# A Mamba-style mixer scan laid out by channel instead of by token

### What is the reference?

```python
proj = input_states @ in_proj_w.T                  # gate, x, B, C, dt
xBC = silu(conv(xBC) + conv_b)                     # 4 taps along the tokens
y_intra = einsum(scores, x)                        # scores = (C.B) * exp(cum_i - cum_j) * dt_j
y_inter = einsum(C * exp(cum), previous state)
y = y_intra + y_inter + D * x                      # 128 heads of 64, 8 groups, state 128
g = y * silu(gate)
g = g * rsqrt(mean(g*g over the group) + eps) * norm_w
out = g @ out_w.T
```

### What was edited?

The scan puts channels in the partitions. The scaled x of a head is the stationary operand (64 columns), the head pairs stream past it, and two heads are stacked in the upper and lower half of a bank's partitions, so y comes out by channel and is not transposed. The state product is likewise turned round, in 128-column pieces. The growth factor of a token, which was a per-partition factor, is spread over channels by a matmul with a selection table and an exponential on ScalarE. x is scaled by dt straight from the transpose bank. The factor for the state moves from VectorE to GpSimd, the skip term to ScalarE. The square sums go to bank T and the output product is cut in halves that stand among the other products; the last projection uses bank O and stands behind the first exponents; two of the gates are made with a tanh. The late output weights of a group's first iteration are all split in its first chunk. Projections come in another order. The core of the diff:

```diff
-                def skip(c):
+                def late_x(c):
                     if c == 0:
-                        w.gone("y_in")
-                        w.need("kept", MT + 1)
-                        w.need("group_tab", 3)
-                    elif c == 1:
-                        w.need("y_done", 2)
+                        w.gone("new_full")
+                        w.need("part", 4)
+                        w.need("x_dt", MT)
+                        w.need("exps", 1)
                     else:
-                        w.need("y_in", c - 1)
-                    pool.tensor_tensor(heads(skip_x[:]), heads(x_tok[:, c]),
-                                       skip_s[:].unsqueeze(2).to_broadcast([P, GH, HW]), ALU.mult)\
-                        .then_inc(q["skip_done"], 1)
+                        w.need("new_full", 2 * c)
+                    pool.tensor_tensor(heads(x_late[:]), heads(x_dt[:, c]), per_head(rest_s, c), ALU.mult)\
+                        .then_inc(q["x_late"], 1)
+                def with_skip(c, h):
+                    w.need("from_done", 2 * (c - 1) + h + 1)
+                    w.need("skipped", MT)
+                    m = tiles_of(h)
+                    pool.tensor_tensor(grown[:, m], grown[:, m], skipT[:, m, toks(c)], ALU.add).then_inc(q["z_done"], 1)
...
                 for n in range(NPROJ):
                     weights(n)
-                    if n in (2, 3):
-                        low(w, 0, n - 2)
-                    if n == 6:
+                    if n in (1, 2):
+                        low(w, 0, n - 1)
+                    if n == 4:
                         root(w, 0)
-                skip(0)
+                late_x(0)
                 for c in range(NC):
+                    if c:
+                        low(w, c, 0)
+                        low(w, c, 1)
+                        with_skip(c, 0)
+                        with_skip(c, 1)
                     if 0 < c < NC - 1:
                         w.need("s_done", 2 * c)
                         w.need("silu", CONVS)
-                        w.need("exps", 3)
+                        w.need("exps", 2)
                         pool.tensor_tensor(heads(old_state), heads(state[:]), per_head(chunk_s, c), ALU.mult)\
                             .then_inc(q["old_done"], 1)
-                    if c:
-                        low(w, c, 0)
-                        low(w, c, 1)
-                        w.need("from_done", 2 * c)
-                        w.need("skip_done", c + 1)
-                        pool.tensor_tensor(y[:], y[:], skip_x[:], ALU.add).then_inc(q["y_in"], 1)
-                    if c < NC - 1:
-                        skip(c + 1)
+                    if c < NC - 2:
+                        late_x(c + 1)
                     if c:
                         root(w, c)
...
+                def skip(k):
+                    w.need("silu", k + 3)
+                    if k == 0:
+                        w.need("group_tab", 3)
+                        w.gone("z_done")
+                        w.gone("y_sum")
+                    act.activation(skipT[:, k], act_x[:, k % 2], ACT.Copy, scale=skip_s[:, k:k + 1])\
+                       .then_inc(q["skipped"], 1)
...
+                def growth(c, h):
+                    w.need("g_full", 2 * (c - 1) + h + 1)
+                    if c == 1:
+                        w.gone("y_sum", 2 * NC - 1 + h)
+                    else:
+                        w.need("y_sum", 2 * (c - 1) + h + 1)
+                    act.activation(grown[:, tiles_of(h)], by_tile(A[h]), ACT.Exp, scale=-1.0).then_inc(q["g_done"], 1)
...
-            def turn_y(w, j, h):
+            def square_sums(w, j):
+                w.after("mean", j)
                 if j:
-                    w.need("y_done", 2 * j - 1 + h)
-                else:
-                    w.gone("y_done", 2 * NC - 1 + h)
-                if h == 1:
-                    w.need("u_done", 2 * j + 1)
-                elif j:
                     w.need("cb_done", j + 1)
                 else:
-                    w.gone("u_done")
-                for m in range(4):
-                    mm = pe.transpose(T[:, toks(m)], y[:, toks(4 * h + m)], ident[:])
-                mm.then_inc(q["yT"], 1)
-            def square_sums(w, j):
-                w.after("out_done", j)
+                    w.gone("cb_done")
                 w.need("sq_sum", 2 * j + 2)
-                pe.matmul(O[:, 0:1], square_sum[:, 0], ones[:, 0:1], start=True, stop=False)
-                pe.matmul(O[:, 0:1], square_sum[:, 1], ones[:, 0:1], start=False, stop=True).then_inc(q["ss"], 1)
-            def out(w, j, first=0, last=MT):
-                w.need("u_lo", 2 * j + 2)
-                if j == 1 and w.b == 0:
-                    w.need("o_lo", MT)
-                w.need("mean", j + 1)
-                for m in range(first, last):
+                pe.matmul(T[:, 2 * P:2 * P + 1], square_sum[:, 0], ones[:, 0:1], start=True, stop=False)
+                pe.matmul(T[:, 2 * P:2 * P + 1], square_sum[:, 1], ones[:, 0:1], start=False, stop=True)\
+                  .then_inc(q["ss"], 1)
+            def out(w, j, h):
+                w.need("u_lo", 2 * j + h + 1)
+                if h == 0:
+                    w.after("out_done", j)
+                    if j == 1:
+                        w.need("late_gate", 2)
+                        if w.b == 0:
+                            w.need("o_lo", MT)
+                for m in range(h * MT // 2, (h + 1) * MT // 2):
                     mm = product(pe, O[:], u_hi[:, m], u_lo[:, m], o_hi[:, m], o_lo[:, m], m == 0, m == MT - 1)
-                if last == MT:
+                if h == 1:
                     mm.then_inc(q["out"], 1)
...
+                def growths(c, h):
+                    w.need("m_done", QUADS * (c - 1) + 3 + h)
+                    for i in range(MT // 2):
+                        at = 2 * P * (h * MT // 2 + i) + HW
+                        mm = pe.matmul(A[h][:, toks(i)], picks[:, at:at + P], parts[0:96, toks(c)], start=True,
+                                       stop=True)
+                    mm.then_inc(q["g_full"], 1)
                 def within(n):
                     c, k = n // QUADS, n % QUADS
                     w.need("m_done", n + 1)
...
+                    if c == 0:
+                        w.need("x_dt", 2 * k + 2)
                     if k % 2 == 0:
                         if c:
-                            w.need("y_done", 2 * c - 1 + k // 2)
+                            w.need("u_done", 2 * (c - 1) + k // 2 + 1)
                         else:
-                            read(NPROJ - 4 + k // 2)
+                            read(14 + k // 2)
                     for h in range(4):
-                        at = (4 * (k % 2) + h) * HW
+                        at, row = 2 * (k % 2) + h // 2, HW * (h % 2)
                         col = (4 * k + h) * HW
-                        mm = pe.matmul(Y[k // 2][:, at:at + HW], pairs[:, n % PS, h], x_dt[:, col:col + HW],
-                                       start=True, stop=True)
+                        mm = pe.matmul(Y[k // 2][row:row + HW, toks(at)], x_dt[:, c, col:col + HW],
+                                       pairs[:, n % PS, h], start=True, stop=True)
                     mm.then_inc(q["y_full"], 1)
                 def from_state(c, h):
                     w.need("s_done", 2 * (c - 1) + h + 1)
-                    pe.matmul(S[h][:], cT[:, toks(c)], half(state, h), start=True, stop=True)\
-                      .then_inc(q["from_full"], 1)
+                    for i in range(MT // 2):
+                        mm = pe.matmul(S[h][:, toks(i)], state[:, toks(h * MT // 2 + i)], cT[:, toks(c)], start=True,
+                                       stop=True)
...
-                for n in range(NPROJ):
+                for n in range(NPROJ - 1):
                     project(n)
-                    if n < 2:
-                        turn_y(w, 0, n)
+                    if n == 1:
+                        square_sums(w, 0)
                     if n == 2:
                         w.need("tab", 2)
-                        w.need("u_done", 2)
+                        w.need("mean", 1)
                         for c in range(NC):
                             mm = pe.transpose(T[0:96, toks(c)], cum_s[:, c].rearrange("p r h -> p (r h)"), ident[:])
                         mm.then_inc(q["cumT"], 1)
-                    if n == 3:
-                        square_sums(w, 0)
-                    if n in (4, 5):
-                        turn(n - 4)
-                    elif n >= 6 and n % 2 == 0:
-                        turn((n - 4) // 2 + 1)
-                    if n == 5 and w.b == 0:
-                        out(w, 0)
-                turn(MT)
+                        out(w, 0, 0)
+                        out(w, 0, 1)
+                    if n in TURN_AT:
+                        turn(TURN_AT[n])
                 exponents(0)
                 exponents(1)
```

(243 more changed lines are left out.)

134 lines of the change are left out of this document (61 added, 73 removed).

### Where does the old version spend its time?

One profiled execution on the slowest core, in us unless ns is written; L12 is line 12 of the kernel. 1 busy time (PEld: TensorE's weight loads), 2 busy tenths in 40 slices (PEclk: granted clock), 3 DMA queues, 4 the chain that ended last, 5 costly groups with the idle time before them and its releaser, 6 DMA issues. The chain is left out here.

```text
span 3397.4 us, 50579 instructions
## 1 busy us (share of the span) xinstructions
PE 3115.6 (92%) x15612; PEld 2522.7 (74%) x15612; DVE 1965.6 (58%) x3062; ACT 1546.0 (46%) x3028; POOL 1330.8 (39%) x941
## 2 busy tenths in 40 slices
PE   6999999999798789989989989989989989989698
PEld 5888888888676567767767767767767767767586
DVE  5666666666442366566566566566566566566451
ACT  3556555566221535435535535535535535535220
POOL 3343433342122244444444444444444344344221
PEclk9999999999899889989989989989989999989899
DMA  1000000000110111111211211211211211211011
GB/s 62 32 31 31 19 31 12 31 31 1 44 47 18 57 38 51 54 38 48 57 35 48 60 32 48 63 30 47 65 31 45 67 32 42 67 29 39 31 48 46
DMA packets 72693, 138.99 MB, mean 41 GB/s; under 512 B 13152, under 2 KB 14560, under 8 KB 71456
## 3 DMA queue, kind: packets, MB, share of 16 engines
q1 hardware_dynamic: 72480, 136.33, 13.3%
HBM read 133.41 MB, written 2.10 MB: 40 GB/s over the span
## 5 line engine op out<-in xcount | busy, mean ns | idle before, releaser
L1016 POOL TENSOR_TENSOR mx_w_lo<-mx_raw,mx_w_hi 128x512 fp32r<-128x512 f32 x288 | 371.2, 1291 | 425.0 <-ACT mx_w_hi L1087 424.6
L1334 PEld LDWEIGHTS mx_Y<-mx_x_dt,mx_pairs 128*128 128x128 f32 x2048 | 280.3, 203 | 48.4 <-DVE mx_pairs L1486 19.5
L1004 POOL TENSOR_TENSOR mx_u_lo<-mx_u,mx_u_hi 128x512 fp32r<-128x512 f32 x130 | 173.8, 1339 | 352.4 <-ACT mx_u_hi L1072 352.4
L1334 PE MATMUL mx_Y<-mx_x_dt,mx_pairs 128*128 128x64 f32 x2048 | 276.6, 281 | 17.1 <-DVE mx_pairs L1486 17.1
L1072 ACT ACTIVATE mx_u_hi<-mx_u 128x512 fp32r<-128x512 f32 x130 | 82.0, 631 | 437.9 <-DVE mx_u L1422 437.9
L1029 POOL TENSOR_TENSOR mx_skip_x<-mx_x_tok,mx_skip_s 128x1024 f32<-128x1024 f32 x64 | 149.2, 2331 | 276.4 <-DVE mx_y L1505 178.3
L91 PE MATMUL mx_O<-mx_o_hi,mx_u_lo 128*128 128x512 f32 x520 | 224.7, 432 | 25.3 <-DVE mx_mean_square L1434 25.3
L366 POOL TENSOR_TENSOR at_by_cos<-at_by_cos,at_by_sin 128x512 f32<-128x512 f32 x80 | 103.3, 1291 | 351.8 <-DVE at_by_sin L509 351.8
L1087 ACT ACTIVATE mx_w_hi<-mx_raw 128x512 fp32r<-128x512 f32 x288 | 178.9, 627 | 123.6 <-DMA mx_raw<-in_w_mix 122.4
L1452 DVE SCALAR_TENSOR_TENSOR mx_acc<-mx_A,mx_conv_s,mx_acc 128x511 f32<-128x511 f32 (+2 forms) x192 | 143.5, 747 | 144.1 <-ACT mx_acc L1106 139.6
L1452 DVE SCALAR_TENSOR_TENSOR mx_acc<-mx_Y,mx_conv_s,mx_acc 128x511 f32<-128x511 f32 (+2 forms) x192 | 143.6, 748 | 131.9 <-ACT mx_acc L1106 127.4
(11 more groups left out here) (226 smaller groups left out, 8902.2 us busy)
## 6 DMA issues: line engine op xcount, KB each, us to landing
mx_raw<-in_w_mix SPq DMA_DIRECT2D x352, 256.0 KB, 2.6
rope_stage<-in_w_qkv SPq DMA_DIRECT2D x8, 1536.0 KB, 6.4
f_raw<-in_L_gu SPq DMA_DIRECT2D x20, 512.0 KB, 3.3
rope_stage<-in_w_o SPq DMA_DIRECT2D x8, 1024.0 KB, 5.3
f_d_raw<-in_L_d SPq DMA_DIRECT2D x20, 256.0 KB, 2.8
tables_signs<-mx_parts SPq DMA_DIRECT2D x192, 4.0 KB, 1.7
keep_resid<-in_x SPq DMA_DIRECT2D x1, 2048.0 KB, 8.6
out<-keep_resid SPq DMA_DIRECT2D x1, 2048.0 KB, 7.5
```

What stands on the lines that cost most here:

```text
L1004: pool.tensor_tensor(u_lo[:, m], u[:, m], u_hi[:, m].bitcast(F32), ALU.subtract)\
L1016: pool.tensor_tensor(w_lo[:, n % WS], raw[:, load_no(w.b, "w", n) % 2], w_hi[:, n % WS].bitcast(F32), ALU.subtract).then_inc(q["w_lo"], 1)
L1334: mm = pe.matmul(Y[k // 2][:, at:at + HW], pairs[:, n % PS, h], x_dt[:, col:col + HW], start=True, stop=True)
```

### What were the times without the change?

| what | value |
|---|---|
| median of 3 runs | 3398.59 us (3395.55 to 3404.29) |
| profiled execution, its span | 3399.09 us, 3397.4 us |
| TensorE matmul busy | 3115.6 us (92%) |
| VectorE, ScalarE, GpSimd busy | 1965.6, 1546.0, 1330.8 us |
| ScalarE's copy of u's high part (L1072), mean of 130 | 631 ns |
| mean granted clock, whole run | 0.959 of full speed |
| mixer's loop, 1150 to 3190 us: TensorE busy, clock | 1907.05 of 2040 us, 0.96 |
| one group, 1899 to 2150 us: TensorE busy, VectorE busy | 236.32, 156.51 of 251 us |
| its first projections, 1899 to 1957 us: TensorE busy, clock | 56.21 of 58 us, 1.00 |
| start of its first scan, 1957 to 2022 us: TensorE busy, clock | 55.13 of 65 us, 0.87 |

### Did it help?

Slower: a run takes 1.5% more time than it did.

The changed kernel takes 3450.93 us against 3397.07 us before: ratio 1.0152, 95% interval 1.0135 to 1.0169, so 1.5% slower. The forecast was 3360 us.

A forecast was written before the change was run, and what follows sets the result against it. The prediction took TensorE to bound the mixer, busy 236 of 251 us of one group. Work -65, old waits with clock -70 and new waits +95 summed to -40 us: 3360 us, range 3285 to 3430.

The forecast's parts named there:

- the old waits: TensorE's waits for head pairs (50 us) and the mean ahead of the output product (25 us); with the clock, -70 us.
- The work: TensorE's work in the mixer: transposes of y, growth products and within-chunk product together about -65 us.
- the transposes of y: Turning y, 0.44 us per four transposes, twice a chunk: 56 us go over 64 chunks.
- the growth products: Eight added bf16 matmuls of 128 columns in 48 chunks: some 21 us more work.
- the within-chunk product: Takes 215 us in all; up to 107 us less if stacked heads run side by side, 30 us of it counted.
- The wait for the square sums: Behind projection 1: 3 us in each of 16 iterations, 50 us, with perhaps 20 us of lower clock behind.
- The wait for the scaled x: Scaling x from the transpose bank follows three VectorE taps and may hold the third transpose 1.5 us: 25 us.
- The late output weights: All four ahead of the first gated chunk: about 6 us of wait every other iteration, already netted in the -70 us.
- The clock: TensorE's granted clock, 0.87 at a group's scan start: gain counted within -70 us, perhaps 20 us lost behind the square sums.
- the new waits: TensorE's waits at the square sums and the scaled x, with lower clock: together +95 us.
- The way to slower that was named: Stacked heads run in turn, square-sum and late-weight waits each drop the clock: near 3425 us; slower overall given 0.30.

### Why was the prediction wrong?

The forecast was 3360 us (3285 to 3430), faster; the kernel took 3450.93 us, 1.5% more than before.

**The main cause.** The new order of the work makes TensorE wait at three new places in the mixer: for the square sums, for the scaled x, and for the growth factors that ScalarE makes behind the late output weights. Behind 46 of the 48 such waits of over 3 us it then runs at half clock for 2.5 to 7 us. In the mixer's loop its idle time rose from 125 to 234 us and the cost of the lower clock from 74 to 142 us, 177 us together; the 122 us that the layout saves in work do not cover them. Easing the three waits by order alone, with the layout unchanged, brought the kernel to 3276.9 us, 3.7% below the kernel before.

In the forecast's terms, waits and clock together were to cost 25 us more (70 off for the old waits, 95 on for the new) and cost 177 more. That the work came out 57 us better than forecast hid over a third of this miss.

**The work: right in kind, too small.** The forecast took 65 us off: 56 for the transposes of y, 21 back for the growth products, 30 for the within-chunk product. Measured was 122. The growth products cost 0.45 us per eight, 22 us in 48 chunks, as expected. The mis-sized term is the within-chunk product: eight heads went from 1.68 us (twice 0.84) to 1.03, which is 83 us over 128 half chunks, where 30 were counted for lack of a row.

**The old waits: gone, as forecast.** The waits for the head pairs (50 us) and for the mean ahead of the output product (25 us) are no longer there.

**The wait for the square sums: the right size, but not its clock.** The forecast took 3 us in each iteration and 20 us of clock, 70 us together. The wait came to 53.9 us in 16 times. Moving the sums between the halves of the output product gave 78 us back; in the loop the clock cost 58 us less and the idle time was only 27 us shorter. That 70 and 78 us lie so close is in part luck.

**The wait for the scaled x: the wait that was mis-sized most.** The forecast gave it 1.5 us once an iteration, 25 us. It was 96.4 us: 3.6 to 3.7 us once in each iteration, and a second wait of 3.9 to 4.8 us in the first iteration of each group (3.67 and 4.03 us in the iteration shown). VectorE does three taps (2.32 us) and the add of the previous output (0.74) before it scales, and it had itself stood for 3.33 us until ScalarE, busy nearly without a gap from 1950 to 1959 us, came to the first tap that the three build on; the last x tiles bring a second such meeting, which the forecast did not look for. Scaling ahead of the taps gave 65 us back, left 49 us of waits, and lowered the cost of the clock by 43 us.

**The late output weights: expected, and netted away.** The forecast saw about 6 us in every other iteration, and they came at 7.07; but it held them inside a saving of 70 us for the old waits and their clock, so they never stood beside it as a cost. Ahead of the wait shown, ScalarE stood for 5.21 us for the loads of the last two weights. Splitting two of the four weights ahead of the scan gave 35 us back.

**The clock: the largest miss.** Some 20 us of lower clock were set down for the new waits, and of the 70 us taken off for the old ones some 43 must have been clock (75 us of waits, less about 48 for the late output weights). So the forecast had the clock 23 us cheaper in all; it came 68 us dearer, from 73.7 to 141.5. The rows show one slow stretch behind nearly each wait: after 3.67 us of standing, TensorE ran for 6 us at a granted clock of 0.50, the lower of its two levels (1.2 of 2.4 GHz), where a projection's row is followed by the next after 0.43 us instead of 0.23. The Trainium skill says in "TensorE: Matmul & The Clock Gate", under "The HAM clock gate", that the array runs at 1.2 GHz when it has been idle and at 2.4 GHz when busy; the trace agrees with these two levels (0.50 and 1.00). That the heads and not the waits lowered the clock is ruled out: with all heads as in the changed kernel and the waits eased, the mean clock over the run rose from 0.936 to 0.965.

**The way to slower that was named: half right.** The forecast saw 3425 us if the stacked heads ran in turn and the waits at the square sums and the late weights each dropped the clock. The waits and the clock came. The heads did not run in turn by its own sum, which gave 1.72 us per eight for that against 1.03 measured, and the scaled x was not in it.

**What stays open.** How the 64-column product gets its speed. Each product leaves two rows, and from one start to the next they take 0.105 us for 64 columns past 128 stationary ones (0.84 us for 8), 0.112 for 128 past 128 and 0.064 for 128 past 64: here the time follows the stationary columns. A weight load shrank with them, from 0.192 us (median) for 128 columns to 0.137 for 64. But the old state product took 0.43 us per row of 512 columns, and at that rate 128 columns would take 0.108 us, so a shorter load alone would not give 0.064: either the rows of the two halves overlap or a 64-column product streams faster, and no run tells these apart. In "TensorEngine Tiling (Array Packing)", under "Key Properties", the Trainium skill says that different tiles of the array can load and multiply in parallel. No run here shows whether they did: with two heads of one half first and then two of the other, eight heads took 1.08 us instead of 1.03, but in that order too each head has a neighbour in the other half. The other parts of the change, such as the skip term on ScalarE and the gates by tanh, were not tried by themselves, and neither was moving waits in the kernel before.

### What carries over to other kernels?

When a change takes work off the engine that sets the time, walk the new order of each engine and ask, for every product, what the engine that feeds it does just before: a feeder that stands behind three taps cost 96 us here, more than any single saving of work. Price a wait of some 3 us on TensorE with the slow stretch that follows it, not by its length alone: where the square sums no longer held TensorE up, 58 us came back in the clock and 27 us in idle time. And before a slower layout is given up, move the waits: the same layout went from 1.5% slower to 3.7% faster by order alone.

### What did the runs show of the hardware that had not been expected?

An fp32 product of 128 columns past 64 stationary columns, two heads stacked in the halves of a bank, takes 0.064 us per row of the trace from start to start (1.03 us for 16 rows, two to a product), against 0.112 us for 128 columns past 128 stationary ones (1.79 us for 16 rows of the state product in the next chunk, 2033.51 to 2035.30). Two heads of one half and then two of the other, instead of turns, changes this by 5%.

Not every wait of that length is followed by the lower clock: after 3.32 us ahead of the square sums the clock was 0.50 for 6 us (1934 to 1940 us), after 3.27 us at the same place in the next iteration it stayed at 1.00 (2068 to 2072 us).
